# Three attention layers: the next batch's projection in slice 3, its scores from slice 1, each stack half loaded in the turn of its parts

## The chip, the cores and the metric

The kernel runs on one core of one Trainium2 chip. The metric is the device time in microseconds (us) of one execution. The core has five engines that matter here, each with an instruction queue that it works through in order: TensorE (PE), VectorE (DVE), ScalarE (ACT), GpSimd (POOL), and SyncE (SP), which here only issues DMA transfers.

## The reference, cut to what matters

Four layers, each `x = x + attention(xn) * silu(ffn(xn))` with `xn = layernorm(x)`, over 16 batches of 256 tokens of width 128. Layers 0, 2 and 3 have softmax attention with 16 heads (layer 0 over all tokens, layers 2 and 3 causal, layer 3 with rotary embedding); layer 1 is a recurrent scan. Cut to what the change touches:

```python
q = split_heads(x @ Wq.T); k = split_heads(x @ Wk.T); v = split_heads(x @ Wv.T)
scores = einsum('bhnd,bhmd->bhnm', q, k) * SCALE
out = einsum('bhnm,bhmd->bhnd', softmax(scores), v)
x = x + (out @ Wo.T) * silu(ffn(xn))
```

## The kernel before, in words

`attention_layer` is called for layers 0, 2 and 3. One batch is one unit of work, and the work on it is spread over four **turns**. A turn `t` is the code of `body(t)` on every engine. It works on four batches at once: `prev` = t-1, `cur` = t, `nxt` = t+1, `new` = t+2. Turns run from -2 to 16; those in the middle are a hardware loop over pairs of turns. A turn has eight **slices** `s`; what stands in a slice, and in which order inside it, is written out by hand on each engine.

What happens to a batch, in order:

- In its first turn (as `new`): layernorm on DVE and POOL gives `xn`; PE turns it round into bank `M` (L361) and ACT copies it to `xnT`. That is in slice `turn_new` = 3. In slice `turn_new + 1` PE computes the projections for queries and keys (L377 and L378 in layers 0 and 2, L370 and L371 in layer 3, where DVE and POOL then apply the rotation, L569 and L603).
- The projected rows are split into three bf16 parts, `high` (ACT L477, slice `split`), `rest` (DVE L498) and `middle` (ACT L483) in slice `split + 1`, and `low` (DVE L504) in slice `split + 2`. `split` is `turn_new + 2` with rotary embedding and `turn_new + 1` without. SP writes each part to DRAM (`parts_dram`, L216, two transfers per part) and reads them back in another layout into `stack` (L201): two transfers for heads 0 to 7 (half 0) and two for heads 8 to 15 (half 1).
- As `nxt`: PE computes for each head the scores into banks `S` (`scores`, L235/L252/L254, in layer 0 L257/L258), two heads a slice, from slice 2 on. DVE takes each row's maximum (`rowmax`, L540/L541/L543). When eight heads are done, PE turns the maxima round into `M` (L330), ACT copies (L435) and DVE forms the second row (L527) of `shift`, and SP writes the two rows into `stack` (`send_shifts`, L187). Half 0 does that in slice 6, half 1 in slice 2 of the next turn (`SHIFT_SLICE`).
- As `cur`: PE computes the scores again, transposed and with the shift inside (`scoresT`, banks `T`, L235/L274/L276 or L279/L280), two heads a slice. ACT takes the exponential (L426). PE multiplies with the values (`values`, L298, 16 matmuls for four heads, in slices 2, 4, 6 and in slice 0 of the next turn), ACT copies the result (`oTn`, L414).
- As `prev`: PE turns `oTn` back into `M` in two parts (`turn_back`, L310, slices 1 and 2: "turn0", "turn1"), DVE divides by the sums (L559, L561); in layers 0 and 3 PE turns `o` round (L386, slice 5, "turnO") and applies the output projection (L394, slice 7, "out"). DVE and POOL add the gated result to `X`.

**Bank `M`** is one PSUM bank that all the small jobs share: v, turn0, shift1, turn1, xnT, proj, turnO, shift0, out. `BankJobs` holds them in the order in which PE comes to them; `M.freed` makes PE wait, before each job, until the reader of the job before it is done:

```python
jobs = [("v", 1, v_act, "v"), ("turn0", -1, norm_dve, "mul0"), ("shift1", 0, shift_dve, "half1"),
        ("turn1", -1, norm_dve, "mul1"), ("xnT", 2, xnT_act, "xnT")]
```

So after turn0 and turn1 PE may not touch `M` until DVE's second operation (L561) is done, and after shift0 and shift1 not until DVE's L527 is done.

Two FFN helpers add work to the slices: in layer 0 `SwigluFfn` on PE, ACT and DVE in slices 1, 3, 5 and 7; in layers 2 and 3 `GatheredFfn`, whose mix on DVE (L2238 or L2242, and L2247) is in slice 4, its tanh on ACT in slice 5, its gate on DVE in slice 6.

## Time and profile before

| | us |
|---|---|
| median of 3 runs | 2186.86 |
| lowest and highest | 2180.95, 2191.05 |
| the profiled execution: its own time | 2168.23 |
| the profiled execution: span of the trace | 2166.4 |
| PE busy in the span | 1700.9 (79%) |
| DVE, ACT, POOL busy | 1255.5, 898.1, 549.0 |

The rows further down come from the profiled execution. The three attention layers have their full turns at 68 to 400 us (layer 0), 1201 to 1484 us (layer 2) and 1817 to 2123 us (layer 3). A turn is counted from one values projection (L348) to the next.

### The profile page before, as it was taken

The page shows a single profiled execution, that of the slowest core. Times are in us where ns is not written, and L with a number is a line of the kernel's source. Part 1 is how long each engine was busy: PE and PEld are TensorE (multiplying, and loading weights), DVE is VectorE, ACT ScalarE, POOL GpSimd, SP SyncE. Part 2 cuts the span into 40 slices and gives each one's busy share as a digit, 9 for nine tenths or more (in the row PEclk, how much of TensorE's full clock was granted, in tenths as well). Part 3 has the DMA queues.
Part 4 walks back from the last instruction along what each step waited for, and adds up shares of the span by engine and source line. Part 5 has one row for each costly group of instructions (what it writes and reads, how often), then busy time and mean ns, then how long its engine had stood idle before and what let it go on. Part 6 is the DMA issues. An engine that isn't in the chain of part 4 may idle for free. (4 is left out here: it accounts for less than half of the span.)

```text
span 2166.4 us, 47926 instructions
## 1 busy us (share of the span) xinstructions
PE 1700.9 (79%) x13392; PEld 1292.1 (60%) x13393; DVE 1255.5 (58%) x4237; ACT 898.1 (41%) x2189; POOL 549.0 (25%) x831
## 2 busy tenths in 40 slices
PE   1888888868888876998995788888453776888887
PEld 1565556546666754777994566555453664666665
DVE  3777777646667654443443677775451216777774
ACT  0566666623333322343552555555000213454544
POOL 1011111012122213552222223322354003333331
PEclk9999999978898886999997999999555987999999
DMA  7233233179500000001223433432001224344441
GB/s 226 66 78 65 59 71 74 32 202 291 148 0 0 0 1 13 30 30 41 62 62 103 101 87 88 100 87 54 17 15 40 90 61 93 85 91 92 89 94 45
DMA packets 213936, 161.62 MB, mean 75 GB/s; under 512 B 21964, under 2 KB 196974, under 8 KB 213460
## 3 DMA queue, kind: packets, MB, share of 16 engines
q1 hardware_dynamic: 197936, 134.16, 24.9%
q0 software_dynamic: 10496, 19.31, 3.7%
q10 hardware_dynamic: 5412, 7.03, 1.0%
q8 instruction: 45, 0.74, 0.2%
q14 instruction: 47, 0.39, 0.1%
HBM read 69.04 MB, written 92.80 MB: 75 GB/s over the span
## 5 line engine op out<-in xcount | busy, mean ns | idle before, releaser
L426 ACT ACTIVATE prob<-T 128x384 f32<-128x384 f32 (+1 forms) x768 | 362.9, 525 | 165.7 <-PE T L276 126.5
L541 DVE TENSOR_REDUCE rowmax<-S 128x1 f32<-128x256 f32 x512 | 210.8, 412 | 0.0
L540 DVE TENSOR_REDUCE rowmax<-S 128x1 f32<-128x128 f32 x512 | 144.4, 282 | 106.8 <-PE S L254 104.6
L543 DVE TENSOR_REDUCE rowmax<-S 128x2 f32<-128x512 f32 x256 | 164.1, 682 | 49.4 <-PE S L258 49.4
L235 PE MATMUL T<-tri,ident_b 128*128 128x256 bf16 x512 | 143.9, 281 | 53.2 <-DMA stack<-shift 42.0
L235 PE MATMUL S<-tri,ident_b 128*128 128x256 bf16 x512 | 145.1, 283 | 51.4 <-DMA stack<-parts_dram 48.4
L298 PE MATMUL O<-prob,vaug 128*32 128x256 f32 (+1 forms) x3072 | 183.5, 357 | 1.4 <-ACT prob L426 1.4
L414 ACT ACTIVATE oTn<-O 128x256 f32<-128x256 f32 x192 | 73.8, 384 | 189.9 <-PE O L298 189.9
L254 PE MATMUL S<-stack 65*128 65x256 bf16 x512 | 143.3, 280 | 0.0
L274 PE MATMUL T<-stack 128*128 128x256 bf16 x512 | 142.5, 278 | 0.0
L632 POOL TENSOR_TENSOR X<-X,gated 128x256 f32 (+1 forms) x48 | 34.9, 728 | 409.9 <-DVE gated L577 407.5
L298 PEld LDWEIGHTS O<-prob,vaug 128*32 128x32 f32 x3072 | 81.1, 110 | 69.4 <-issue 33.8
L252 PE MATMUL S<-stack 65*128 65x128 bf16 x512 | 116.0, 227 | 0.0
L276 PE MATMUL T<-stack 128*128 128x128 bf16 x512 | 114.0, 223 | 0.0
L591 POOL TENSOR_SCALAR var_eps<-mean_var 128x2 f32<-128x2 f32 x48 | 10.7, 223 | 388.7 <-DVE mean_var L515 388.6
L235 PEld LDWEIGHTS T<-tri,ident_b 128*128 128x128 bf16 x512 | 50.9, 99 | 83.9 <-DMA stack<-shift 35.5
L235 PEld LDWEIGHTS S<-tri,ident_b 128*128 128x128 bf16 x512 | 50.7, 99 | 68.9 <-DMA stack<-parts_dram 26.8
L330 PE MATMUL M<-ident,rowmax 128*8 128x128 f32 x192 | 36.6, 272 | 66.1 <-DVE o L561 39.7
L1082 ACT ACTIVATE prob<-S,l_b 128x128 f32<-128x128 f32 x144 | 45.1, 364 | 83.2 <-PE S L1049 81.8
L691 PEld LDWEIGHTS F<-W,prob 128*128 128x128 f32 x512 | 64.8, 192 | 23.2 <-issue 23.2
L1798 POOL DMA_INDIRECT sorted_x<-turned,l_index x64 | 63.0, 985 | 56.5 <-DVE l_counts L1748 24.5
L279 PE MATMUL T<-stack 128*128 128x256 bf16 x256 | 66.8, 283 | 11.6 <-DMA stack<-shift 6.2
(388 smaller groups left out, 4371.3 us busy)
## 6 DMA issues: line engine op xcount, KB each, us to landing
stack<-parts_dram SPq DMA_DIRECT2D x192, 192.0 KB, 4.2
parts_dram<-parts SPq DMA_DIRECT2D x96, 192.0 KB, 2.3
sparse_x<-zeros SPq DMA_DIRECT2D x1, 16896.0 KB, 62.1
sparse_y<-zeros SPq DMA_DIRECT2D x1, 16896.0 KB, 120.8
parts_dram<-parts SPq DMA_DIRECT2D x96, 128.0 KB, 1.9
parts_dram<-parts SPq DMA_DIRECT2D x96, 64.0 KB, 1.6
prob<-sparse_x SPq DMA_DIRECT2D x72, 64.0 KB, 1.7
sparse_y<-prob POOLq DMA_DIRECT2D x72, 64.0 KB, 1.8
```

Source lines behind the costliest of these rows:

```text
L235: pe.matmul(bank[:, 0:384].rearrange("p (a c) -> p a c", a=3)[:, 0:3:2, :], m.ident_b[:, :], m.tri2[:, tri, :, :], start=True, stop=False, ...
L252: pe.matmul(S[:, 0:128], rows[:, 0:128], cols[:, 0:128], start=False, stop=False, skip_group_check=True)
L254: pe.matmul(S[:, 128:384], rows[:, 128:256], cols, start=False, stop=True, skip_group_check=True).then_inc(score_pe.sem, 1)
L274: pe.matmul(T[:, 0:256], cols[:, 0:128], rows, start=False, stop=False, skip_group_check=True)
L276: pe.matmul(T[:, 256:384], cols[:, 128:256], rows[:, 128:256], start=False, stop=True, skip_group_check=True).then_inc(scoreT_pe.sem, 1)
L279: pe.matmul(T[:, 0:256], cols[:, 0:128], rows, start=True, stop=True)
L298: mm = pe.matmul(m.O[32 * j:32 * j + 32, c + lo:c + N], m.vaug[u][:, k, h, :], p, start=(k == 0), stop=(k == TT - 1), skip_group_check=True)
L414: act.activation(m.oTn[u][:, g, :], m.O[:, c:c + N], ACT.Copy).then_inc(av_act.sem, 1)
L426: act.activation(m.prob[:, h % PRING, 0:W], m.T[h % 2][:, 0:W], ACT.Exp, scale=scale)\
L540: dve.tensor_reduce(m.rowmax[:, 0, h:h + 1], S[:, 0:128], AX.X, ALU.max)
L541: r = dve.tensor_reduce(m.rowmax[:, 1, h:h + 1], S[:, 128:384], AX.X, ALU.max)
L543: r = dve.tensor_reduce(m.rowmax[:, :, h:h + 1], S[:, :].rearrange("p (k c) -> p k c", k=TT), AX.X, ALU.max)
```

## The change

- `turn_new` becomes 2: `xn` is turned round in slice 2, the projection is in slice 3, and every split step is one slice earlier.
- Scores start one slice earlier: pair `s - 1` of `nxt` in slice `s` (before `s - 2`), and only the last pair of `cur` is left over for slice 0 of the next turn. The shifts follow: half 0 in slice 5, half 1 in slice 1.
- Within a slice the shift's transposes now stand behind the scores on PE, and its DVE operation behind the slice's row maxima.
- SP loads a batch's stack at the end of the turn that made its parts, not at the start of the next one, and waits for each half by itself: half 0 until `scoresT` has used heads 0 to 7 of the batch that has the buffer, half 1 until it has used heads 8 to 15.
- The order of jobs on bank `M` follows.

```diff
-SHIFT_SLICE = (6, 2)
+SCORES_LAG = 1
+SHIFT_SLICE = (4 + SCORES_LAG, SCORES_LAG)
...
-        turn_new = 3
+        turn_new = 2
...
-        jobs = [("v", 1, v_act, "v"), ("turn0", -1, norm_dve, "mul0"), ("shift1", 0, shift_dve, "half1"),
+        jobs = [("v", 1, v_act, "v"), ("shift1", 0, shift_dve, "half1"), ("turn0", -1, norm_dve, "mul0"),
                 ("turn1", -1, norm_dve, "mul1"), ("xnT", 2, xnT_act, "xnT")]
         if not rope:
             jobs += [("proj", 2, proj_act, proj_act.names[-1])]
-        if project:
-            jobs += [("turnO", -1, oT_act, "oT")]
         jobs += [("shift0", 1, shift_dve, "half0")]
         if project:
-            jobs += [("out", -1, fin_dve, "gated")]
+            jobs += [("turnO", -1, oT_act, "oT"), ("out", -1, fin_dve, "gated")]
...
             def body(t):
-                b = t.batch(1)
-                if b is not None:
-                    u = (t.parity + 1) % 2
-
-                    sp.wait_ge(parts_out.sem, parts_out.at(b, "low"))
-                    if exists(b - 2):
-                        sp.wait_ge(scoreT_pe.sem, scoreT_pe.at(b - 2, f"h{HEADS - 1}"))
-                    for half in range(2):
-                        hs, width = HEADS // 2 * half, HEADS // 2 * N
-                        for o in range(2):
-                            sp.dma_start(m.stack[o][u][0:ROWS, hs:hs + HEADS // 2, :].rearrange("p h n -> p (h n)"),
...
+                if b is not None:
+                    u = t.parity
+                    sp.wait_ge(parts_out.sem, parts_out.at(b, "low"))
+                    for half in range(2):
+                        hs, width = HEADS // 2 * half, HEADS // 2 * N
+                        if exists(b - 2):
+                            sp.wait_ge(scoreT_pe.sem, scoreT_pe.at(b - 2, f"h{hs + HEADS // 2 - 1}"))
+                        for o in range(2):
+                            sp.dma_start(m.stack[o][u][0:ROWS, hs:hs + HEADS // 2, :].rearrange("p h n -> p (h n)"),
...
+                    if nxt is not None:
+                        F.tensor(pe, nxt, q, s)
+                    for b, u, pair in ((cur, p, s + HEADS // 2 - SCORES_LAG), (nxt, q, s - SCORES_LAG)):
+                        if b is not None and 0 <= pair < HEADS // 2:
+                            scores(t, b, u, 2 * pair)
+                            scores(t, b, u, 2 * pair + 1)
                     for b, half in ((cur, 1), (nxt, 0)):
                         if b is None or s != SHIFT_SLICE[half]:
                             continue
...
-                    if nxt is not None:
-                        F.tensor(pe, nxt, q, s)
-                    for b, u, pair in ((cur, p, s + 6), (nxt, q, s - 2)):
-                        if b is not None and 0 <= pair < HEADS // 2:
-                            scores(t, b, u, 2 * pair)
-                            scores(t, b, u, 2 * pair + 1)
```

On DVE the same move is made: row maxima first, then the shift (L527), then `xn` (L521), then the FFN's part.

How it moves instructions, at three places of layer 3. In these rows `M<-ident,oTn` is turn_back, `M<-ident,rowmax` a shift, `M<-ident,xn` the xnT job, `M<-ident,o` turnO, `O<-prob,vaug` the values, T and S the two kinds of scores; line numbers are those of each kernel.

**PE, slices 1 and 2.** Before, turn0 ends slice 1, and the two transposed heads of slice 2 stand between it and shift1:

```order
L310 MATMUL M<-ident,oTn 128x128 x4
L235 MATMUL T<-tri,ident_b 128x2x128
L274 MATMUL T<-stack 128x256
L276 MATMUL T<-stack 128x128
L235 MATMUL T<-tri,ident_b 128x2x128
L274 MATMUL T<-stack 128x256
L276 MATMUL T<-stack 128x128
L325 REGISTER_ALU
L330 MATMUL M<-ident,rowmax 8x128 x2
```

Now the shift stands behind the second head of the scores, directly before turn0:

```order
L232 MATMUL S<-tri,ident_b 128x2x128
L249 MATMUL S<-stack 128x128
L251 MATMUL S<-stack 128x256
L333 MATMUL M<-ident,rowmax 8x128 x2
L302 REGISTER_ALU
L307 MATMUL M<-ident,oTn 128x128 x4
L232 MATMUL T<-tri,ident_b 128x2x128
```

What moved: two jobs of bank `M` that had other work between them now follow each other. At the end of slice 2 it was, before, turn1 and then the heads of slice 3 (xnT came at that slice's end):

```order
L298 MATMUL O<-prob,vaug 32x256 x4
L298 MATMUL O<-prob,vaug 32x128 x4
L310 MATMUL M<-ident,oTn 128x128 x4
L235 MATMUL T<-tri,ident_b 128x2x128
L274 MATMUL T<-stack 128x256
L276 MATMUL T<-stack 128x128
L235 MATMUL T<-tri,ident_b 128x2x128
```

and now xnT stands directly behind turn1:

```order
L295 MATMUL O<-prob,vaug 32x256 x4
L295 MATMUL O<-prob,vaug 32x128 x4
L307 MATMUL M<-ident,oTn 128x128 x4
L353 ISA
L358 MATMUL M<-ident,xn 128x128 x2
L232 MATMUL T<-tri,ident_b 128x2x128
L271 MATMUL T<-stack 128x256
```

What moved: xnT is one slice earlier and has no work between itself and turn1.

**PE, slices 5 and 6.** Before, turnO ended slice 5 and shift0 came in slice 6 behind the two transposed heads:

```order
L386 MATMUL M<-ident,o 128x128 x2
L235 MATMUL T<-tri,ident_b 128x2x128
L274 MATMUL T<-stack 128x256
L276 MATMUL T<-stack 128x128
L235 MATMUL T<-tri,ident_b 128x2x128
L274 MATMUL T<-stack 128x256
L276 MATMUL T<-stack 128x128
L325 REGISTER_ALU
L330 MATMUL M<-ident,rowmax 8x128 x2
```

Now shift0 is in slice 5, and turnO directly behind it:

```order
L232 MATMUL S<-tri,ident_b 128x2x128
L249 MATMUL S<-stack 128x128
L251 MATMUL S<-stack 128x256
L333 MATMUL M<-ident,rowmax 8x128 x2
L383 MATMUL M<-ident,o 128x128 x2
L263 REGISTER_ALU
L232 MATMUL T<-tri,ident_b 128x2x128
```

What moved: the two jobs changed places, and nothing stands between them.

**SP, one turn.** Before, a turn's queue begins with the four stack loads, behind the store (`out<-X`) of the turn before and the loop's branch (the loads sit behind their waits, L197):

```order
L197 ISA
L201 DMA stack<-parts_dram 48x2048 x4
L184 ISA
L187 DMA stack<-shift 1x8x256 x2
L212 ISA
L216 DMA parts_dram<-parts 128x3x256 x2
L184 ISA
L187 DMA stack<-shift 1x8x256 x2
L212 REGISTER_ALU
L216 DMA parts_dram<-parts 128x2x256 x2
L216 DMA parts_dram<-parts 128x256 x2
L224 ISA
```

Now the loads stand behind the last part's transfers, two and two, and the store comes after them:

```order
L202 DMA parts_dram<-parts 128x3x256 x2
L183 ISA
L186 DMA stack<-shift 1x8x256 x2
L198 REGISTER_ALU
L202 DMA parts_dram<-parts 128x2x256 x2
L202 DMA parts_dram<-parts 128x256 x2
L209 ISA
L213 ISA
L215 DMA stack<-parts_dram 48x2048 x2
L213 REGISTER_ALU
L215 DMA stack<-parts_dram 48x2048 x2
L221 ISA
```

What moved: the stack loads went ahead of the store, into the turn of the parts; no transfer is added.

## Rows read from the trace of the kernel before

**Rows 1.** The page, parts 5 (busy us, mean ns) and 6 (us to landing)
```profile
L541 DVE TENSOR_REDUCE rowmax<-S 128x1 f32<-128x256 f32 x512 | 210.8, 412 | 0.0
L540 DVE TENSOR_REDUCE rowmax<-S 128x1 f32<-128x128 f32 x512 | 144.4, 282 | 106.8 <-PE S L254 104.6
...
L414 ACT ACTIVATE oTn<-O 128x256 f32<-128x256 f32 x192 | 73.8, 384 | 189.9 <-PE O L298 189.9
...
parts_dram<-parts SPq DMA_DIRECT2D x96, 64.0 KB, 1.6
```

**Rows 2.** Windows: fourteen turns each of layers 0, 2 and 3
```profile
68.30:400.50 332.20, 290.93 (x2508) 197.91 (x2506) 243.30 (x525) 206.60 (x476) 40.13 (x66) 0.97 0.30 68
1200.80:1484.20 283.40, 231.17 (x2543) 168.69 (x2541) 205.40 (x710) 164.41 (x405) 94.95 (x140) 0.99 0.41 93
1817.40:2122.80 305.40, 260.57 (x2676) 194.49 (x2674) 228.12 (x751) 156.75 (x404) 100.78 (x154) 0.96 0.42 91
```

**Rows 3.** Windows: a turn of layer 0, two of layer 3, a stretch
```profile
281.40:304.60 23.20, 20.25 (x185) 13.90 (x181) 17.58 (x39) 14.75 (x34) 3.11 (x7) 1.00 0.28 64
1969.10:1990.30 21.20, 17.98 (x196) 13.50 (x193) 16.49 (x56) 11.14 (x29) 7.32 (x12) 1.00 0.44 94
1990.30:2012.90 22.60, 19.46 (x196) 14.57 (x192) 16.29 (x55) 11.26 (x29) 7.21 (x11) 0.92 0.41 88
1997.05:2000.46 3.41, 3.41 (x28) 2.57 (x20) 1.33 (x6) 1.37 (x3) 0.00 (x0) 0.50 0.32 43
```

**Rows 4.** Waits of PE, two turns of layer 2 (us in total, times, longest)
```profile
PE T L235 <- DMA stack<-shift: 3.4, 4, 1.5
```

**Rows 5.** Waits of PE, two turns of layer 0
```profile
PE M L330 <- DVE o L561: 3.3, 2, 1.7
```

**Rows 6.** Timeline, layer 3, turn from 1969.1: slices 1 and 2
```profile
1969.67 1.73 SPq L201 DMA_DIRECT2D stack<-parts_dram  x4
...
1972.47 0.38 PE L330 MATMUL M<-ident,rowmax 128*8 128x128 f32 x2 [0.56 <-DVE o L561]
...
1973.29 0.41 DVE L527 SCALAR_TENSOR_TENSOR shift<-M,shift 8x256 bf16<-8x256 f32 x1 [0.97 <-ACT shift L435]
...
1974.62 0.28 PE L235 MATMUL S<-tri,ident_b 128*128 128x256 bf16 x1 [1.77 <-DMA stack<-parts_dram]
...
1976.06 0.66 PE L310 MATMUL M<-ident,oTn 128*128 128x128 f32 x4
...
1977.05 0.29 DVE L561 TENSOR_TENSOR o<-M,rsum 128x128 f32<-128x128 f32 x1
```

**Rows 7.** Timeline, same turn: from the projection to the next stack load
```profile
1979.95 0.70 PE L370 MATMUL F<-xnT,l_A 128*128 128x256 f32 x2
...
1981.90 1.58 POOL L603 TENSOR_TENSOR rc<-turned 128x256 f32<-128x256 f32 x2 [6.04 <-DVE turned L569]
...
1983.60 0.63 ACT L477 ACTIVATE parts<-rc 128x512 bf16<-128x512 f32 x1
...
1984.26 0.69 DVE L498 TENSOR_TENSOR rest<-rc,parts 128x512 f32<-128x512 f32 x1 [0.30 <-ACT parts L477]
...
1986.09 0.62 ACT L483 ACTIVATE parts<-rest 128x512 bf16<-128x512 f32 x1
...
1987.00 0.67 DVE L504 TENSOR_TENSOR parts<-rest,parts 128x512 bf16<-128x512 f32 x1
...
1987.16 1.92 SPq L216 DMA_DIRECT2D parts_dram<-parts  x4
...
1991.08 0.78 SPq L201 DMA_DIRECT2D stack<-parts_dram  x2
```

**Rows 8.** Timeline, layer 2: projection, second half of the mix, stack load
```profile
1433.27 0.70 PE L377 MATMUL M<-xnT,l_A 128*128 128x256 f32 x2
...
1434.02 0.62 DVE L2247 SCALAR_TENSOR_TENSOR W<-W,l_share_of 128x128 f32<-128x128 f32 x2
...
1441.35 0.79 SPq L201 DMA_DIRECT2D stack<-parts_dram  x2
```

More of the change, by code:

```diff
@@ L220, in body @@
                     send_shifts(nxt, (t.parity + 1) % 2, 0)
+                if b is not None:
[7 more added lines that the diff above has]
+                            sp.dma_start(m.stack[o][u][0:ROWS, hs:hs + HEADS // 2, :].rearrange("p h n -> p (h n)"),
+                                         m.parts_dram[u, o].rearrange("s d x -> (s d) x")[:, width * half:width * (half + 1)])\
+                              .then_inc(stacks_in[half].sem, 16)
                 b = t.batch(-1)
@@ L515, in body @@
                             dve.bn_aggr(m.mean_var[:, k, :], m.stats[:, k, :]).then_inc(ln_dve.sem, 1)
-                    if s == 1 and new is not None:
-                        dve.wait_ge(ln_pool.sem, ln_pool.at(new, "rstd"))
-                        if exists(new - 1):
-                            dve.wait_ge(xnT_act.sem, xnT_act.at(new - 1, "xnT"))
-                        for k in range(TT):
-                            dve.tensor_scalar(m.xn[:, k, :], xtile(m.X, new, k, 1), m.mean_var[:, k, 0:1],
-                                              m.rstd[:, k:k + 1], ALU.subtract, ALU.mult).then_inc(ln_dve.sem, 1)
-                    for b, half in ((cur, 1), (nxt, 0)):
-                        if b is None or s != SHIFT_SLICE[half]:
-                            continue
-                        dve.wait_ge(shift_act.sem, shift_act.at(b, f"half{half}"))
-                        dve.scalar_tensor_tensor(m.shift[half][:, 1, :], m.M[0:8, 0:N], -1.0, m.shift[half][:, 0, :],
-                                                 ALU.mult, ALU.subtract).then_inc(shift_dve.sem, 1)
-                    for b, pair in ((cur, s + 6), (nxt, s - 2)):
+                    for b, pair in ((cur, s + HEADS // 2 - SCORES_LAG), (nxt, s - SCORES_LAG)):
                         if b is None or not 0 <= pair < HEADS // 2:
@@ L545, in body @@
                             r.then_inc(max_dve.sem, 1)
+                    for b, half in ((cur, 1), (nxt, 0)):
+                        if b is None or s != SHIFT_SLICE[half]:
+                            continue
+                        dve.wait_ge(shift_act.sem, shift_act.at(b, f"half{half}"))
+                        dve.scalar_tensor_tensor(m.shift[half][:, 1, :], m.M[0:8, 0:N], -1.0, m.shift[half][:, 0, :],
+                                                 ALU.mult, ALU.subtract).then_inc(shift_dve.sem, 1)
+                    if s == 1 and new is not None:
+                        dve.wait_ge(ln_pool.sem, ln_pool.at(new, "rstd"))
+                        if exists(new - 1):
+                            dve.wait_ge(xnT_act.sem, xnT_act.at(new - 1, "xnT"))
+                        for k in range(TT):
+                            dve.tensor_scalar(m.xn[:, k, :], xtile(m.X, new, k, 1), m.mean_var[:, k, 0:1],
+                                              m.rstd[:, k:k + 1], ALU.subtract, ALU.mult).then_inc(ln_dve.sem, 1)
                     if nxt is not None:
```

2 lines of the change are left out of this document (removed).

## The prediction

> **What bounds the kernel now.** I read the profile by stage. The change touches only the three attention layers, and there each layer does fourteen like turns: 23.73 us each in layer 0, 20.24 in layer 2, 21.81 in layer 3 (332.20, 283.40 and 305.40 over 14) [rows 2]. The reader is to see that PE is the busiest engine in all three, with only 2.9, 3.7 and 3.2 us of each turn not busy, while DVE is free for 5.5 us or more. So what PE waits for is what a turn is worth, and a round trip over other engines is paid in full unless PE has other work ahead of it.
>
> Next, what PE waits for. In layer 3 it is the stack: 1.77 us before the first scores of slice 2, and 0.56 us before shift1, for turn0's division on DVE [rows 6]. In layer 2 it is the shift transfer, 3.4 us in two turns [rows 4]; in layer 0 it is again turn0's division, 3.3 us in two turns [rows 5]. That last wait matters: bank `M` already costs 1.7 us a turn in layer 0 although two transposed heads stand between turn0 and shift1.
>
> Layer 3 also has a loop that closes over the engines. From the projection (1979.95) to the next stack load (1991.08) it is 11.13 us, from a load (1969.67) to the scores that need it (1974.62) 4.95, from those scores to the projection 5.33 [rows 6, 7]. The sum is 21.4, against a turn of 21.20 [rows 3]: the projection, the parts, the stack and the scores wait for each other in a ring, and whatever lengthens it lengthens the turn. In layer 2 the same ring is 8.08 + 4.95 + about 5.3 = 18.3 of 20.24 [rows 8, 2], so it has 1.9 us of slack.
>
> **What it removes.** Scores, parts and loads all move by one slice, so the distance from the projection to the scores stays the same number of slices. The stack wait goes only as far as the ring gets shorter. It does in one place: the loads no longer stand behind the store and the branch. The last parts transfer of 64 KB is issued some 0.45 us before 1989.08 (1987.16 + 1.92), and such a one lands after 1.6 us [rows 1, 7], so at 1990.3; the load went at 1991.08. That is 0.7 us gained in layer 3 and nothing to mention in layer 2, where shift0's transfers, in SP's queue both before and after, take that time. The shift waits shrink, since both shifts are a slice earlier; the 0.56 and 1.7 us before shift1 go. No instruction is added or dropped.
>
> **What it adds on PE.** Three pairs of `M` jobs now stand back to back.
> - shift1, then turn0 (slice 1). From the transposes (1972.47) to the end of DVE's operation (1973.70) is 1.23 us; less the 0.38 of the transposes themselves, PE idles 0.85 at least [rows 6]. But DVE's operation now stands behind the slice's two heads of maxima, 2 x (0.412 + 0.282) = 1.39 us in layer 3 [rows 1]. The transposes come directly behind those heads' scores, so DVE begins on the maxima some 0.5 us after the scores began and ends its shift at about 0.5 + 1.4 + 0.4 = 2.3; PE is ready after 0.9 (two heads and the transposes): 1.4 at most. I take 1.3 (1.4 in layer 0).
> - turn1, then xnT (slice 2). From 1976.06 to 1977.34 is 1.28 us, less 0.66: 0.62 at least [rows 6]; behind two heads of maxima again, I take 0.9 (1.3 in layer 0, whose FFN part delays DVE, as its 1.7 us wait shows).
> - shift0, then turnO (slice 5, layers 0 and 3). 0.85 at least. In layer 3 DVE first does `rest` (0.69), which waits for the `high` part, then the maxima: I take 2.2, in layer 0 1.7. Behind the waiting turnO stand on ACT the copy `oT` and, behind that, the `middle` part; so the parts wait for it too.
>
> **The ring afterwards.** Layer 3, projection to load: `high` (1983.60 before) now shares its slice with a values copy of 0.384 us that waits for PE [rows 1, 7], 0.7 us later; `middle` behind `oT` adds 1.5. Of these 2.2 us SP's queue hides 0.5, for it was itself late with its 1.92 us of transfers. So 11.13 + 1.7 - 0.7 = 12.1; the load 4.95; scores to projection 5.33 with one values block fewer and turn0 and shift1 more (about nil) plus the two waits of 1.3 and 0.9, so 7.5. Sum 24.6, and since the same sum was 0.2 too high before, 24.4 at the full clock instead of 21.20.
> Layer 2: DVE's mix (two pairs of about 0.62) now stands between `rest` and `low` and delays the last part by 1.1: 9.2 + 4.95 + 7.5, less 0.2, is 21.4 instead of 20.24. The ring, which had slack, becomes the bound there.
> Layer 0: the ring has slack; PE's sum counts. 23.20 [rows 3] + 1.4 + 1.3 + 1.7 - 2.9 (all that was idle) = 24.7.
>
> **The clock.** Between 1990.30 and 2012.90 the granted clock fell to 0.50, the 1.2 GHz level, for 3.41 us (1997.05 to 2000.46), right behind the shift1 and stack waits; that turn took 22.60 instead of 21.20, so 1.4 us [rows 3]. Layer 3's mean of 21.81 says that this happens in about every second turn. With longer waits in a closer cluster I expect it in each turn in layer 3 (+0.9 to 24.4, some of it hidden in the stack wait), and add 0.5 in layer 0 and 0.3 in layer 2. The Trainium skill (TensorE: Matmul & The Clock Gate, "Part 1: The HAM clock gate") says that the throttled state is the default and that activity releases it. By that rule more waiting on PE means more time at the low level; the trace agrees, since the clock fell behind the waits and not in the dense stretches. It speaks against this change; taken further than the rows do, it gives the third rival.
>
> **The sum.** Layer 3: 25.3 - 21.81 = 3.5. Layer 2: 21.7 - 20.24 = 1.5. Layer 0: 25.2 - 23.73 = 1.5. Together 6.5 x 14 = 91 us. The turns at each layer's ends I leave out: the last batch's scores start a slice earlier and so leave one slice more behind them, about 2 us a layer, against a few shorter shift waits. The profiled execution took 2168.23 and becomes 2259; the median of the runs is 18.6 above it, and becomes 2186.9 + 91 = **2278**.
>
> **The rivals.**
> 1. *Only the bare round trips* (10%). If DVE gets to each of them at once, layer 0 is 23.2 + 0.85 + 0.62 + 0.85 - 2.9 + 0.5 = 23.1, layer 2 the ring of 18.3 + 1.5 = 19.8, layer 3 21.4 - 0.7 + 1.5 = 22.2: together -0.6 x 14, so 2178. For it: DVE is free a quarter of the time. Against: its queue is in order and the maxima stand in front.
> 2. *Faster* (5%): half 0's two loads have the DMA engines to themselves, because half 1's are held for head 15. If the 4.95 us fall by 1.5, the ring shortens by that in layers 2 and 3; with rival 1 that is 2178 - 42 = 2136. It decides only if `low` has landed before `scoresT` reaches head 15; by my working head 15 is done some 10 us after the projection and `low` lands at 12, so half 1 follows at once and the loads overlap as before.
> 3. *The clock falls twice a turn and more* (15%). One more such stretch per turn in each layer is 1.4 x 14 x 3 = 59 us: 2337.
> 4. *The round trips are there, but the parts are not later* (8%), because ACT and DVE catch up: layer 3 24.4 - 1.7, layer 2 21.4 - 1.1. With the clock's share that is 91 - 39 = 52: 2239.
> My forecast has 62%.
>
> **Range and chances.** The forecast's own uncertainty is about 0.7 us in each layer's turn, 30 us. 2210 to 2330 holds it, rival 4 and part of rival 3, and leaves out rivals 1 and 2 and the far end of 3. A difference under 0.5% (11 us) can't be told from none. Faster 0.08 (rival 2, part of 1), same 0.07, slower 0.85.
>
> **What would show it.** In the trace after: a wait of 0.9 to 1.5 us before turn0 for DVE's shift, 0.6 to 1.3 before xnT for DVE's division, 0.9 to 2.3 before turnO for DVE's shift, none before shift1; the stack wait in layer 3 at 2 us or more, and a new one of about 1 us in layer 2; turns of about 25, 22 and 25 us. I am wrong if the stack wait is gone in layer 3, or if the three new waits sum to less than 2 us a turn.

## The result and the profile after

| | before | after |
|---|---|---|
| median of 4 runs, us | 2187.63 | 2235.18 |
| lowest and highest | 2180.95, 2191.05 | 2229.85, 2239.28 |
| profiled execution: own time, span | 2168.23, 2166.4 | 2235.7, 2234.0 |

The changed kernel is slower: ratio 1.0216, 95% interval 1.018 to 1.0251. That is 47.5 us between the medians.

The rows below come from one traced execution of each kernel, and the one of the kernel before was an unusually quick one. It took 2168.23 us at a mean granted clock of 0.894, while 55 later executions of that kernel took 2170.93 to 2203.5 us at 0.878 to 0.893. So the traces differ by 67.6 us of span and the medians by 47.5, and the losses by layer below add up to the larger figure.

By stage, fourteen turns each of layers 0, 2 and 3 after the change, in the windows view (stretch, its length, busy us of PE, PEld, DVE, ACT, POOL, then the mean granted clock, DMA share, GB/s):

```profile
70.10:400.20 330.10, 279.13 (x2509) 194.45 (x2507) 238.75 (x530) 205.04 (x474) 40.40 (x67) 1.00 0.31 68
1201.80:1503.50 301.70, 244.85 (x2543) 170.33 (x2541) 203.10 (x710) 161.92 (x405) 94.77 (x140) 0.97 0.39 87
1836.80:2187.40 350.60, 279.98 (x2677) 203.96 (x2675) 226.93 (x751) 157.81 (x404) 101.14 (x154) 0.88 0.39 80
```

Beside [rows 2] the turn goes from 23.73 to 23.58 us in layer 0, from 20.24 to 21.55 in layer 2, from 21.81 to 25.04 in layer 3. Together that is 4.39 us, times fourteen 61 us, of the 67.6 us that the span grew. So by the traces layer 0 lost nothing on balance, and layer 3 alone lost 45 us. Its granted clock fell to 0.88 on average, where layer 0 shows 1.00 and had 0.97 before. Layer 0's balance has three parts. Its first turn got shorter (22.7 to 19.5 us). A turn without a fall of the clock got longer (23.1 to 23.3 before, 23.8 to 24.0 now). And the turns of 24.8 and 24.9 us, each of which had a fall, are gone.

One trace is not exact to a few tenths of a us a turn: e1, e5, e7 and e8 below change nothing in layer 2, and there it shows 20.92 to 21.11, where the changed kernel shows 21.55.

What PE waits for in layer 3, two turns (us in total, times, longest):

```profile
PE M L383 <- DVE shift L534: 3.7, 2, 1.9
PE M L307 <- DVE shift L534: 2.3, 2, 1.2
PE M L358 <- DVE o L558: 1.5, 2, 0.8
PE S L232 <- DMA stack<-parts_dram: 1.3, 2, 0.8
```

The three waits on bank `M` are there: before turnO (L383), turn0 (L307) and xnT (L358). The wait before shift1 is gone. The stack wait is 0.8 us at most in these two turns (1.77 before [rows 6]), but they are two of the calm ones. Over the fourteen turns it is 1.5 us a turn, where before it was 1.75 (24.5 us in all), and up to 3.4:

```profile
PE S L232 <- DMA stack<-parts_dram: 21.1, 14, 3.4
```

Layer 2, two turns:

```profile
PE M L307 <- DVE shift L534: 2.2, 2, 1.2
PE S L232 <- DVE rowmax L525: 2.2, 2, 1.1
PE M L358 <- DVE o L558: 1.5, 2, 0.8
PE S L232 <- DMA stack<-parts_dram: 1.1, 2, 0.6
PE T L232 <- DMA stack<-shift: 0.8, 2, 0.4
```

The shift transfer, 3.4 us before [rows 4], is down to 0.8. In its place stand turn0 and xnT, and a wait that the prediction did not have: 1.1 us before scores of slice 5, where `low` and the FFN's mix stand on DVE ahead of the maxima of the scores before. The ring of layer 2, from a projection to the first scores that need its stack:

```profile
1405.48 0.60 PE L374 MATMUL M<-xnT,l_A 128*128 128x256 f32 x2
...
1414.42 1.72 SPq L215 DMA_DIRECT2D stack<-parts_dram  x4
...
1419.30 0.28 PE L232 MATMUL S<-tri,ident_b 128*128 128x256 bf16 x1 [0.58 <-DMA stack<-parts_dram]
```

The next projection starts at 1426.65, so it is 8.94 + 4.88 + 7.35 = 21.2 us, and most turns without a fall of the clock take 20.9 to 21.2. So the ring sets the turn of layer 2 now.

Layer 0 has the same three waits on `M` as layer 3, with a shorter one before turnO:

```profile
PE M L307 <- DVE shift L534: 2.6, 2, 1.4
PE M L383 <- DVE shift L534: 2.5, 2, 1.3
PE M L358 <- DVE o L558: 1.5, 2, 0.8
```

The ring of layer 3, in the timeline from one projection to the first scores that need its stack:

```profile
1999.21 0.59 PE L367 MATMUL F<-xnT,l_A 128*128 128x256 f32 x2
...
2003.34 0.62 ACT L474 ACTIVATE parts<-rc 128x512 bf16<-128x512 f32 x1
...
2005.73 0.40 DVE L534 SCALAR_TENSOR_TENSOR shift<-M,shift 8x256 bf16<-8x256 f32 x1
2006.16 1.34 SPq L186 DMA_DIRECT2D stack<-shift  x2
...
2006.28 0.41 PE L383 MATMUL M<-ident,o 128*128 128x128 f32 x2 [1.85 <-DVE shift L534]
2006.72 0.38 ACT L466 ACTIVATE oT<-M 128x256 f32<-128x256 f32 x1 [1.46 <-PE M L383]
2007.01 0.62 ACT L480 ACTIVATE parts<-rest 128x512 bf16<-128x512 f32 x1
...
2007.65 1.92 SPq L202 DMA_DIRECT2D parts_dram<-parts  x4
...
2010.88 1.72 SPq L215 DMA_DIRECT2D stack<-parts_dram  x4
...
2015.41 0.28 PE L232 MATMUL S<-tri,ident_b 128*128 128x256 bf16 x1 [0.54 <-DMA stack<-parts_dram]
```

`rest` ends at 2004.76, but `middle` (L480) starts only at 2007.01: it stands behind `oT` (L466), which waits for turnO, which waits for DVE's L534. Projection to load is 11.67 us, load to scores 4.53, and the next projection follows 7.3 us after those scores: 23.5 us.

The clock, two stretches of layer 3 (windows view):

```profile
2030.90:2034.31 3.41, 3.41 (x30) 1.89 (x28) 2.09 (x6) 1.97 (x6) 0.00 (x0) 0.50 0.40 118
...
2041.14:2051.38 10.24, 8.76 (x52) 6.16 (x53) 4.16 (x16) 2.77 (x7) 2.44 (x3) 0.50 0.18 24
```

Turns of layer 3 with one short fall late in the turn, like the first stretch, take 23.5 to 23.9 us; those with 10 us or more at the low level take 27.4 to 28.7; two without any fall take 22.8 and 22.9, since the late fall of the turn before had put off their start. The late fall begins with the end of the wait before turnO or up to 1.1 us behind it, in 11 of the fourteen turns. The long ones begin some 4 us into the turn, around the waits for the stack and before turn0. Over the fourteen turns the record of the granted clock shows 81.5 us at the low level (22.6 before), in layer 2 20.1 (4.4 before), and in layer 0 none (20.5 before).

### The profile page after: what moved, and what is told of

It reads as the page before. It is cut to its first block and busy times, and to the rows that moved or that the text cites. A ratio compares the mean times of both kernels' runs of the same rounds, so it can differ in the third digit from the quotient of the medians.

```text
span 2234.0 us, 47974 instructions
## 1 busy us (share of the span) xinstructions
PE 1731.2 (77%) x13392; PEld 1305.2 (58%) x13393; DVE 1246.7 (56%) x4237; ACT 895.8 (40%) x2189; POOL 548.5 (25%) x831
## 5 line engine op out<-in xcount | busy, mean ns | idle before, releaser
L527 DVE TENSOR_REDUCE rowmax<-S 128x2 f32<-128x512 f32 x256 | 164.8, 686 | 93.3 <-PE S L255 93.2
L232 PE MATMUL S<-tri,ident_b 128*128 128x256 bf16 x512 | 151.5, 296 | 78.1 <-DMA stack<-parts_dram 51.8
L295 PE MATMUL O<-prob,vaug 128*32 128x256 f32 (+1 forms) x3072 | 190.2, 368 | 1.4 <-ACT prob L423 1.4
L251 PE MATMUL S<-stack 65*128 65x256 bf16 x512 | 149.9, 293 | 0.0
L271 PE MATMUL T<-stack 128*128 128x256 bf16 x512 | 147.2, 288 | 0.0
L307 PE MATMUL M<-ident,oTn 128*128 128x128 f32 x384 | 67.0, 300 | 57.4 <-DVE shift L534 53.9
L307 PEld LDWEIGHTS M<-ident,oTn 128*128 128x128 f32 x384 | 43.0, 148 | 85.7 <-DVE shift L534 44.8
L1079 ACT ACTIVATE prob<-S,l_b 128x128 f32<-128x128 f32 x144 | 45.1, 364 | 83.0 <-PE S L1046 81.5
L1795 POOL DMA_INDIRECT sorted_x<-turned,l_index x64 | 62.9, 983 | 56.5 <-DVE l_counts L1745 24.5
L254 PE MATMUL S<-stack 65*128 65x256 bf16 x256 | 65.6, 278 | 12.2 <-DMA stack<-parts_dram 6.9
```

The source lines that it names most:

```text
L232: pe.matmul(bank[:, 0:384].rearrange("p (a c) -> p a c", a=3)[:, 0:3:2, :], m.ident_b[:, :], m.tri2[:, tri, :, :], start=True, stop=False, ...
L251: pe.matmul(S[:, 128:384], rows[:, 128:256], cols, start=False, stop=True, skip_group_check=True).then_inc(score_pe.sem, 1)
L271: pe.matmul(T[:, 0:256], cols[:, 0:128], rows, start=False, stop=False, skip_group_check=True)
L295: mm = pe.matmul(m.O[32 * j:32 * j + 32, c + lo:c + N], m.vaug[u][:, k, h, :], p, start=(k == 0), stop=(k == TT - 1), skip_group_check=True)
L307: mm = pe.transpose(m.M[:, P * g:P * g + P], m.oTn[u][:, g, P * k:P * k + P], m.ident[:, :])
L527: r = dve.tensor_reduce(m.rowmax[:, :, h:h + 1], S[:, :].rearrange("p (k c) -> p k c", k=TT), AX.X, ALU.max)
```

## The experiments

Each was timed beside the kernel before on the same chip. There that kernel took 2186.5 us (e1 to e4), 2178.2 (e5 to e8) and 2182.0 (e9, e10), so the ratios are what is compared; the changed kernel has 1.0216. The last column is from one traced execution each. That one took less than the median in e4 (by 14 us), e2 (9) and above all e8 (20), and more in e3 (6) and e7 (5); the others are within 5 us.

| | ratio, 95% interval | median us | turn of layers 0, 2, 3 |
|---|---|---|---|
| changed kernel | 1.0216 (1.018 to 1.0251) | 2235.18 | 23.58, 21.55, 25.04 |
| e1 | 1.0239 (1.0195 to 1.0283) | 2240.66 | 22.66, 21.09, 26.31 |
| e2 | 0.9977 (0.9952 to 1.0001) | 2178.65 | 23.56, 20.09, 22.56 |
| e3 | 0.9915 (0.9892 to 0.9938) | 2169.0 | 23.92, 20.54, 21.31 |
| e4 | 1.0038 (1.0007 to 1.007) | 2199.99 | 23.63, 21.06, 22.19 |
| e5 | 1.001 (0.9986 to 1.0034) | 2180.87 | 22.67, 20.92, 22.31 |
| e6 | 0.9927 (0.9901 to 0.9952) | 2165.23 | 23.81, 20.16, 21.27 |
| e7 | 1.0182 (1.0135 to 1.023) | 2220.29 | 23.61, 21.11, 24.19 |
| e8 | 1.0138 (1.0091 to 1.0185) | 2209.82 | 22.67, 20.94, 23.92 |
| e9 | 0.9848 (0.9815 to 0.9882) | 2151.34 | 22.70, 19.98, 21.29 |
| e10 | 1.0575 (1.0525 to 1.0625) | 2309.66 | 23.57, 21.38, 30.17 |

### Which part of the change costs: e2, e3, e4

**e2**, the changed kernel with the shifts' turns put ahead of the FFN and the scores on PE, and DVE's shift operation ahead of the maxima:

```diff
+                    for b, half in ((cur, 1), (nxt, 0)):
+                        if b is None or s != SHIFT_SLICE[half]:
+                            continue
...
                     if nxt is not None:
                         F.tensor(pe, nxt, q, s)
...
                             scores(t, b, u, 2 * pair + 1)
-                    for b, half in ((cur, 1), (nxt, 0)):
-                        if b is None or s != SHIFT_SLICE[half]:
-                            continue
...
```

> The changed kernel with the shift's transposes put ahead of the FFN's and the scores' matmuls on PE again, and DVE's shift operation ahead of the slice's row maxima, both still in slices 1 and 5. Theory of the round trips: the scores (0.55 us) and in layer 0 the FFN's matmuls (0.86 us) now cover the trip, and DVE takes it before the maxima; the wait before turn0 falls from 1.06 to 1.36 to at most 0.5 us, that before turnO from 1.3 and 1.86 to at most 0.8; the maxima come some 0.4 us later and may cost the scores a little. Layer 0 -1.8 us a turn, layer 2 -0.8, layer 3 -1.5, together about 55 us under the changed kernel: 2180. Rival, DVE loses the time that PE gains because it waits for ACT's copy in front of the maxima: 2225 to 2240.

**e3**, the kernel before with the stack loads at the end of the turn of the parts, each half by itself:

```diff
             def body(t):
-                b = t.batch(1)
-                if b is not None:
-                    u = (t.parity + 1) % 2
...
                 if nxt is not None and shifts_after == 3:
                     send_shifts(nxt, (t.parity + 1) % 2, 0)
+                if b is not None:
+                    u = t.parity
+                    sp.wait_ge(parts_out.sem, parts_out.at(b, "low"))
+                    for half in range(2):
...
```

> The kernel before with one part of the change alone: SP loads a batch's stack at the end of the turn of its parts, each half once its own eight heads are used. Theory of the ring: only the store and the branch go from the ring, 0.7 us a turn in layer 3 and nothing in layers 0 and 2: about 10 us under the kernel before, 2177. Rival, the loads themselves were what PE waited for, and each half by itself lands sooner: the whole stack wait of 1.8 us a turn goes, 25 us or more: 2162. Rival, SP's wait for the heads holds up the store and the next shift: 2187 or more.

**e4**, the kernel before with `xn` turned in slice 2, the projection in slice 3, the scores where they were. In layer 3 it also issues shift0's transfers behind all the parts, which the changed kernel does not do (there `shifts_after` stays 1):

```diff
-        turn_new = 3
-        shifts_after = 1 if rope else 3
+        turn_new = 2
+        shifts_after = 3
```

> The kernel before with the projection and the split one slice earlier (turn_new 2, shift0's transfers behind all parts on SP), the scores still from slice 2. The ring gets a slice of slack, and xnT stands directly behind turn1. Theory of the ring and the round trips: layer 3's stack wait of 1.8 us goes and 0.8 before xnT comes: -1.0 us a turn; layers 0 and 2 get 0.8 us a turn of new wait: together 14 x (0.8 + 0.8 - 1.0) = 8 us over the kernel before, 2195, less what the clock gives back where it falls less often. Rival, the stack wait is bound to the load's own time and not to the ring: it stays, and the time is 2210 or more.

Measured: 2178.65, 2169.0 and 2199.99 us. The place of the shift inside its slice is what the change costs: with that alone put back, the ratio falls by 0.024 (52 us) and the kernel is as fast as before. e2 moves it back on PE and on DVE at once; no run separates the two. Early loads alone gain 0.0085, 17.5 us and not the 10 expected; e3's trace shows 0.5 us a turn of it in layer 3 and not where the rest is. Moving the projection, with e4's other order on SP, costs 0.0038. The three add up to nearly the whole, 0.024 - 0.0085 + 0.0038 = 0.019 against 0.0216, but not much hangs on that: e4 is not quite a part of the change, the move of the scores was not run alone, and e10 below shows that the loads are worth something else in the changed kernel.

The totals of e2 and e4 came near what was expected (2180 and 2195), their spread over the layers did not. e2 was to gain 1.8, 0.8 and 1.5 us a turn in layers 0, 2 and 3 and gained 0.0, 1.5 and 2.5. e4 was to gain 1.0 in layer 3 and lost 0.4: the stack wait fell to 0.7 us a turn, but the wait for the shift's transfer, now behind the parts on SP, rose from 0.65 to 1.25. So both totals are in part luck.

In e2 the waits that the prediction counted are the ones that changed. Two turns of its layer 2:

```profile
PE S L232 <- DVE rowmax L531: 2.3, 2, 1.1
PE M L358 <- DVE o L558: 1.5, 2, 0.8
PE M L327 <- DVE rowmax L531: 1.2, 2, 0.6
PE M L307 <- DVE shift L517: 0.8, 2, 0.4
```

turn0 (L307) waits 0.4 instead of 1.1 us, since the scores now stand between shift1 and it and DVE comes to the shift first; the price is 0.6 before the shift itself (L327), for the maxima. Both layer 2 and layer 3 gain (1.5 and 2.5 us a turn); layer 0 gains nothing (23.56 against 23.58): turn0 waits 0.5 instead of 1.3, but xnT 1.1 and not 0.8, and shift1 0.6.

e3's stack wait in layer 3 against the 1.77 and 1.9 us of before [rows 6]:

```profile
PE S L233 <- DMA stack<-parts_dram: 2.0, 2, 1.0
```

Over the fourteen turns it is 1.3 us a turn against 1.75.

### What holds the ring of layer 3: e1, e5

**e1**, the changed kernel with turnO and `oT` in slice 6, so that shift0's round trip is covered by the transposed heads of slice 6 and `middle` no longer stands behind `oT`:

```diff
-                    if s == 5 and prev is not None and project:
+                    if s == 6 and prev is not None and project:
```

The same line changes on ACT.

> The changed kernel with turnO (its transposes on PE and the oT copy on ACT) moved from slice 5 to the end of slice 6, so that shift0 and turnO are no longer back to back and the middle part no longer stands behind oT. Layer 2 has no turnO and must not change. Theory of the round trips and the ring: layer 0 loses its wait before turnO (1.3 us a turn, 19 us in all), layer 3 loses 1.86 us a turn and its ring gets shorter, 1.5 to 2 us a turn, 21 to 28 us; total 40 to 47 us under the changed kernel, about 2192. Rival, the clock alone makes the turn longer: only layer 3, where the clock falls every turn, gets faster, by about 1 us a turn, about 2220. Rival, the order does not matter because PE waits for something else instead: 2235 within 10.

Measured: 2240.66 us, a miss by nearly 50. In layer 0 it did about as expected: 22.66 a turn, 0.92 less (1.3 expected), so that wait was on the path there. Layer 2, which has no turnO, shows 0.46 less; it was at the low clock for 6.0 us where the changed kernel's trace has 20.1. In layer 3 turnO waits for nothing any more, and yet a turn takes 26.31 us, more than before the edit. The timeline of e1 tells why:

```profile
1969.73 0.60 PE L367 MATMUL F<-xnT,l_A 128*128 128x256 f32 x2
...
1975.69 0.61 ACT L480 ACTIVATE parts<-rest 128x512 bf16<-128x512 f32 x1
...
1976.69 1.34 SPq L186 DMA_DIRECT2D stack<-shift  x2
...
1978.15 1.92 SPq L202 DMA_DIRECT2D parts_dram<-parts  x4
...
1981.38 1.71 SPq L215 DMA_DIRECT2D stack<-parts_dram  x4
...
1986.08 0.28 PE L232 MATMUL S<-tri,ident_b 128*128 128x256 bf16 x1 [3.44 <-DMA stack<-parts_dram]
```

`middle` is ready at 1976.30, 6.6 us after its projection instead of 8.4 in the changed kernel, but its transfers are issued only at 1978.15. SP's queue is in order, and shift0's two transfers stand in it between `high` and `middle` (`shifts_after` is 1 in layer 3). They wait for the shift and then take 1.34 us to issue. Projection to load is 11.65 us, as before the edit (11.67). The waits that PE no longer has in slice 5 it has in slice 1 instead, in one place, 3.44 us long, and during that wait or right behind it the clock falls, for 6.8 us in most turns (105.5 us low in fourteen turns).

**e5** is e1 and one line for layer 3:

```diff
-        shifts_after = 1 if rope else 3
+        shifts_after = 3
```

> The kernel of e1 (turn of O at the end of slice 6), and in the roped layer 3 half 0's shift transfers issue behind all the parts on SyncE's queue, where they stood between the parts' high transfer and the rest. In e1 the way from the projection to the load stayed 11.65 us although TensorE had the parts earlier. Theory (SyncE's queue sets the ring): the way falls to about 10.2 us, the wait on the stack at slice 1 of 3.3 to 3.6 us falls by as much, the turn of layer 3 goes from 26.3 to 22.3 to 24 us, and the kernel from 2240 to about 2195 us. Rival (the chain from the maxima to the parts sets it, or the clock falls again in every turn whatever the wait): the turn of layer 3 stays above 25.5 us and the kernel at 2230 or more. Layers 0 and 2 as in e1: 22.7 and 21.1 us a turn.

Measured: 2180.87 us, 0.0229 or 50 us off e1, and 22.31 us a turn in layer 3, from 26.31. All that moved is two small transfers on SP:

```profile
2074.14 0.60 PE L367 MATMUL F<-xnT,l_A 128*128 128x256 f32 x2
...
2078.92 3.73 SPq L202 DMA_DIRECT2D parts_dram<-parts  x6
...
2082.70 1.33 SPq L186 DMA_DIRECT2D stack<-shift  x2
2084.25 1.72 SPq L215 DMA_DIRECT2D stack<-parts_dram  x4
...
2085.29 0.28 PE L232 MATMUL T<-tri,ident_b 128*128 128x256 bf16 x1 [1.33 <-DMA stack<-shift]
...
2088.89 0.28 PE L232 MATMUL S<-tri,ident_b 128*128 128x256 bf16 x1 [0.35 <-DMA stack<-parts_dram]
```

Projection to load: 10.11 us (expected about 10.2). The stack wait is 0.35, the shift's own transfer is late by 1.33 instead, and a turn at the full clock takes 22.1. So two chains of equal length held the parts: `middle` behind `oT` on ACT, and behind shift0's transfers on SP. In the changed kernel the one lets `middle` be ready at 2007.63 and the other frees SP's queue at 2007.50. e1 took the first away alone and the load came no earlier. The second was not taken away alone; by these two times that would gain nothing either.

### The clock: e7, e8

Both add matmuls of 512 columns whose result nothing uses, in layer 3 alone, where PE would wait. **e7** is the changed kernel with three of them ahead of the scores of slice 1 and seven ahead of turnO's wait; **e8** is e1 with ten ahead of the scores of slice 1 (`keep_busy(nxt, 10)`) and none in slice 5. The edit of e7:

```diff
+            def keep_busy(b, n):
+                pe.wait_ge(rope_dve.sem, rope_dve.at(b, "rows"))
+                for _ in range(n):
+                    pe.matmul(m.F[0][:, :], m.ident_b[:, :], m.tri2[:, :, :, :].rearrange("p a b c -> p (a b c)"),
+                              start=True, stop=True)
...
+                    if rope and s == 1 and cur is not None and nxt is not None:
+                        keep_busy(nxt, 3)
...
+                    if rope and s == 5 and prev is not None and new is not None:
+                        keep_busy(new, 7)
```

> The changed kernel, and in layer 3 alone ten added matmuls of 512 columns in each turn whose result nothing uses: three ahead of the scores of slice 1, where TensorE waits for the stack, and seven ahead of its wait for half 0's shift in slice 5. They run in time in which TensorE waited 0.6 and 1.9 us. Clock theory (the falls of the granted clock that layer 3 shows, 81.5 us low, cost about 1.2 us a turn and come of those waits): the low time in layer 3 falls under 25 us, the turn from 25.0 to about 23.9 us, the kernel from 2235 to about 2219 us. Rival (the clock falls whatever stands in the waits, or the turn's length is not set by it): the kernel stays at 2235 or goes up by the added matmuls, to 2240 or more.

> The kernel of e1, where TensorE waits 3.3 to 3.6 us for the stack in one place in layer 3 and the granted clock falls right behind that wait in nearly every turn; here ten added matmuls of 512 columns, whose result nothing uses, stand ahead of the scores of slice 1 in layer 3. They take about 2.2 us of the wait. Clock theory: the falls go, the turn of layer 3 goes from 26.3 to about 23.9 us, and the kernel from 2240 to about 2206 us. Rival (the fall doesn't come of the wait): the low time of layer 3 stays near 100 us and the kernel at 2240 or more. Layers 0 and 2 as in e1.

Measured, fourteen turns of layer 3 of e7, and of e1 and of e8:

```profile
1839.90:2178.50 338.60, 284.85 (x2782) 204.43 (x2808) 225.49 (x750) 156.75 (x404) 101.33 (x154) 0.97 0.39 82
```

```profile
1823.00:2191.30 368.30, 290.07 (x2676) 206.71 (x2675) 225.91 (x751) 156.40 (x404) 101.06 (x154) 0.86 0.35 75
```

```profile
1808.20:2143.10 334.90, 288.63 (x2803) 203.31 (x2815) 225.07 (x751) 154.94 (x404) 101.08 (x154) 0.98 0.38 83
```

The mean granted clock goes from 0.88 to 0.97 and from 0.86 to 0.98, the low time from 81.5 to 23.3 us and from 105.5 to 16.5. The turn gets 0.85 and 2.39 us shorter, with more work in it. In the whole kernel the gain is 0.0034 and 0.0101 of the time, 7 and 22 us where 16 and 34 were expected. e7's interval overlaps that of the changed kernel, so its gain rests on the traces; e8's and e1's touch nowhere. e8's trace is of an execution of 2189.59 us, the other four took 2209 to 2211, so the 2.39 us is too much for a usual one. In both kernels a turn without any fall takes 23.2 to 24.2 us (but for e8's first), most of them 23.5 to 23.9: that is the ring at the full clock. What the changed kernel has above it, 25.04 - 23.7 = 1.3 us a turn, is an estimate of the clock's price; e7 took 0.85 of it away and kept 23.3 us of low time.

Where PE waits for the stack, e7 shows what the falls had covered. Two of its turns, neither with a fall:

```profile
PE S L232 <- DMA stack<-parts_dram: 2.7, 2, 1.5
```

That is 1.35 us a turn behind three added matmuls that take 0.6, so 2.0 us of wait in all. In the changed kernel, whose late fall makes the end of a turn slower, 0.5 to 1.0 of it is left in such a turn, and the turn is as long, 23.5 to 23.9 us. Behind its two turns without a fall the stack wait is 2.7 and 1.9. So a short late fall costs nothing there, since the ring is the longer path; the turns that get longer, 26.9 to 28.7 us, are those with a fall early in the turn.

### The loads in the changed kernel: e10

**e10** is the changed kernel with the loads back at the start of the next turn, both halves waiting for the last head again:

```diff
             def body(t):
+                b = t.batch(1)
+                if b is not None:
+                    u = (t.parity + 1) % 2
...
-                if b is not None:
-                    u = t.parity
-                    sp.wait_ge(parts_out.sem, parts_out.at(b, "low"))
...
```

> The changed kernel, with one of its parts undone: the four stack loads stand at the start of the next turn in SyncE's queue, behind the store and the branch, where the kernel before has them. In the changed kernel a load of layer 3 goes at 2010.88, right behind the last part, and the store that would stand ahead of it at 2013.74. Theory: the load goes at about 2014.6, the ring of layer 3 gets 3.7 us longer and the turn 28.5 us; in layer 2, where the load goes at 1414.42 and the next turn begins near 1417.5, the turn gets 2 to 3 us longer; layer 0 has slack and stays. Together about 85 us: 2300 to 2330 us. Rival (the loads have slack, as the prediction took it, with 0.7 us gained in layer 3 alone): 2245 us.

Measured: 2309.66 us, within the range, but not spread as expected. Layer 2 did not move (21.38 against 21.55): it has no store on SP, so nothing stands between the old and the new place of its loads. Here is SP in e10 at layer 2, where the loads of the changed kernel went at 1414.42:

```profile
1412.19 1.33 SPq L186 DMA_DIRECT2D stack<-shift  x2
1414.17 1.72 SPq L200 DMA_DIRECT2D stack<-parts_dram  x4
```

Layer 3 took all of it, 5.1 us a turn and not 3.5, with 187 us of low clock in fourteen turns beside the longer stack wait. That the total fell within the range is luck: the 2.5 us of layer 2 did not come, and layer 3 had more. Layer 3:

```profile
1834.10:2256.50 422.40, 312.66 (x2676) 221.38 (x2674) 227.58 (x751) 159.17 (x404) 101.06 (x153) 0.78 0.30 65
```

So the early loads are worth 17.5 us in the kernel before and some 78 us (0.036) in the changed one, where the parts are ready in the turn itself.

### A version that beats both: e6, e9

**e6** joins e2 with e5's two edits (turnO in slice 6, shift0's transfers behind the parts). **e9** is e6 with the shifts' turns ahead in layers 2 and 3 only, on DVE as here on PE:

```diff
+                    def turn_shifts():
+                        for b, half in ((cur, 1), (nxt, 0)):
...
+                    if causal:
+                        turn_shifts()
                     if nxt is not None:
                         F.tensor(pe, nxt, q, s)
...
+                    if not causal:
+                        turn_shifts()
```

> The kernel of e2 (the shifts' turns ahead of the feed-forward and the scores on TensorE and VectorE), and beside it the turn of O at the end of slice 6 and half 0's shift transfers behind all the parts. Theory: the three places are apart and add up: layer 3 from 22.56 to about 21.0 us a turn, layer 0 from 23.56 to 22.8, layer 2 as in e2 at 20.1, and the kernel from 2178.7 to about 2150 us (2140 to 2165). Rival (the later turn of O pushes the stack wait into one place and the clock falls behind it, as in e1): layer 3 at 23 us or more and the kernel at 2185 or more.

> The kernel of e6, but the shifts' turns stand ahead of the feed-forward and the scores in the causal layers 2 and 3 alone; in layer 0 they stand behind them, as in the changed kernel. Theory: in layer 0 DVE's shift ahead of the maxima made the waits before shift and xnT longer (0.56 and 1.12 us), so there the later place is the better one. Layer 0 as in e5, 22.67 us a turn in place of e6's 23.81; layers 2 and 3 as in e6, 20.16 and 21.27. That is 1.14 x 14 = 16 us under e6, about 2149 us, a ratio to the kernel before near 0.986. Rival (layer 0's turn was longer in e6 for the turn of O in slice 6, not for the shifts' place): layer 0 stays at 23.5 or more and the kernel at 2165.

Measured: 2165.23 us, at the upper end of the range, and 2151.34. In e6 layer 3 came as expected (21.27 for 21.0), layer 2 too, but layer 0 took 23.81 where 22.8 was expected; e9 showed that it was the place of the shifts' turns, and got 22.70 there. e9, fourteen turns of each layer:

```profile
70.10:387.90 317.80, 280.68 (x2508) 193.80 (x2507) 237.24 (x528) 203.98 (x475) 40.50 (x67) 1.00 0.31 70
1194.00:1473.70 279.70, 235.68 (x2542) 166.04 (x2540) 201.72 (x710) 159.58 (x405) 95.72 (x143) 0.99 0.40 94
1807.10:2105.20 298.10, 256.03 (x2676) 186.77 (x2675) 224.76 (x750) 152.55 (x404) 102.48 (x152) 1.00 0.44 93
```

The clock is full in layer 3 as well, and the whole is 1.5% faster than the kernel before: the change's slices are good ones once its new neighbours are parted.

## Why the prediction was right, and where its sizes were off

The sign and the mechanism held. 2278 us was forecast with a range of 2210 to 2330, and it became 2235.18: of the 91 us forecast 47.5 came, about half. Step by step:

- **The three new waits.** They are where the prediction put them. Before turn0: 1.3 forecast (1.4 in layer 0), 1.15 and 1.3 measured. Before xnT: 0.9 (1.3 in layer 0) against 0.77 in every layer; the FFN of layer 0 did not delay DVE there. Before turnO: 2.2 and 1.7 against 1.86 and 1.26. Each is too large by 0.1 to 0.5. In layer 0 they come to 3.3 us, not 4.4, and that 1.1 is more than what its turn at the full clock was overrated by (24.7 against 23.8 to 24.0).
- **The waits that go.** The wait before shift1 went in all three layers, and the shift transfer's wait in layer 2 went from 3.4 to 0.8 in two turns. Right.
- **The ring of layer 3.** Forecast 24.4 us at the full clock, measured 23.5 to 23.9 (also in e7 and e8). Projection to load is 11.67 for 12.1, load to scores 4.53 for 4.95, scores to projection 7.3 for 7.5. Inside the first, `high` came 0.5 us later after its projection (0.7 forecast) and `middle` 1.7 (2.2), and SP's transfers of the parts 1.2 (1.7). The step "`middle` behind `oT` adds 1.5" is seen in the trace, but it was not a cause by itself: e1 took it away and the load came no earlier. The prediction saw SP's queue as cover of 0.5 us; it was a second chain as long as the first.
- **The stack wait.** Forecast at 2 us or more in layer 3, it is 1.5 on average and 0.5 to 1.0 in the turns with only the late fall. So this sign was missed, though the wait is not gone. The forecast had said that part of the clock's price would hide in it, and e7 shows the 2.0 us with the falls away.
- **The loads.** Forecast to gain 0.7 us in the ring of layer 3. In the kernel before, the stack wait and the turn of layer 3 fell by 0.5 (e3). In the changed kernel the same move is worth 5.1 us a turn (e10), since there the parts are out well before the store (2009.57 and 2013.74), which the prediction did not work out.
- **The ring of layer 2.** 21.4 forecast at the full clock, 21.2 measured (8.94 for 9.2, 4.88 for 4.95, 7.35 for 7.5), and it is the bound there, as forecast. One wait was missed, the 1.1 us before scores of slice 5, for maxima behind `low` and the mix; the stack wait is the shorter, 0.5 and not the 1 us forecast. The mean of 21.55 against 21.7 says less, since the same layer shows 20.92 to 21.11 in four other traces.
- **The clock.** Forecast +0.9 in layer 3, +0.5 in layer 0, +0.3 in layer 2. In layer 3 it is about 1.3, by the estimate above. In layer 0 the sign was wrong: the falls, 20.5 us in fourteen turns before, went away altogether. The miss of layer 0 (25.2 forecast, 23.58 measured) is made up of 0.8 for the waits, 0.5 for this clock and 0.3 for the short first turn. So layer 0, forecast at +1.5, came out at -0.15. The Trainium skill (TensorE: Matmul & The Clock Gate, "Part 1: The HAM clock gate") says that activity releases the throttle. The trace agrees in layer 3, where e7 and e8 added activity and got the clock back. It does not bear out what the prediction made of the rule, that more waiting means more low time: layer 0 waits more than before, 3.5 us a turn and not 2.8, in three pieces of 0.8 to 1.4 us instead of one of 1.7 beside smaller ones, and has no fall.
- **The sum.** 91 us forecast for the turns, 61.4 measured: some 23 too much in layer 0, 2 in layer 2, 4 in layer 3. Outside these turns the span grew by 6.2 us more; the prediction had named about 2 us a layer for the ends and left it out. 3.0 us of it stand behind layer 3's fourteen turns, where the low clock has 15.4 us instead of 5.5. And it added the 18.6 us by which the median of before stood above the profiled run, while after the change the profiled run stands 0.5 above the median. 29.6 - 6.2 + 19.1 is the 43 us missed. The largest single part is thus the layer 0 term (23), and next to it these 19 us, which are no mechanism of the change: they come of working from one quick execution.
- **The rivals.** Rival 4 gave 2239 us, nearer than the forecast, but its mechanism did not happen: SP began on the last four transfers of the parts 8.44 us after the projection, before the change 7.21, so they were later by 1.2 us. It came near by luck, because layer 0 was overrated and the trace of before was quick. Rival 1 took only the bare round trips (0.85 and 0.62); they were 1.15 to 1.86 and 0.77. Rival 2 needed the load to get 1.5 us shorter, and it got 0.4 shorter. Rival 3 had one more fall in each turn of every layer; layer 3 has 3.6 times the low time, 4.2 us more a turn, so there it came true, but layer 2 has only 1.1 more and layer 0 none.

What stays open: why the clock falls in layer 3, with waits of 1.86 us in slice 5 and of the stack and turn0 in slice 1, and never in layer 0, with some 1.3 us in each of these slices. The experiments show that less waiting or more matmuls remove them, not what decides.

## What to carry to other kernels

When two jobs that share a bank are moved next to each other, the second pays the whole round trip of the first, plus whatever stands ahead of the reader in its in-order queue. Look at that order inside the slice first: here it was worth 52 us, and the move of the projection's slice some 8 (e4). Where several chains meet in one load, follow all of them back before removing one. e1 shortened PE's and ACT's and found SP's behind it, and so turned scattered waits into one long one, and layer 3 took longer. And do not base a forecast on one execution if others of the same kernel are on record: here that alone was 19 us.

## What the runs showed of the hardware

- A transfer that waits for its semaphore holds every later one of its queue: moving shift0's two issues (1.34 us) behind the parts took 4.0 us out of a turn of layer 3 (26.31 to 22.31). 1.5 us of it is the load's earlier start; e5 is also at the low clock for only 11.7 us in fourteen turns, where e1 was for 105.5.
- The granted clock came back with work that does nothing: ten added matmuls a turn took the mean from 0.86 to 0.98 and shortened the turn by 2.4 us in the trace, and the kernel by 0.0101, although PE had more to do.
- The clock can fall behind waits under 2 us. The late falls of the changed kernel's layer 3 stand right behind one of 1.86 us, and layer 2's, all of 3.41 us, behind one of 1.06 to 1.17. In layer 0 PE has two waits of 1.26 to 1.36 us a turn and the clock never falls, so the length of one wait does not decide.
- e1 waits little more than the changed kernel in layer 3 and loses more. Over fourteen turns PE waits 70.3 us in the changed kernel, 21.1 of it for the stack, the longest 3.4. In e1 it waits 75.6 us, 51.6 of it for the stack, the longest 5.6. The low time is a third longer and the turn 1.3 us. Whether that comes of the one place or of the larger sum, no run separates.
